# A post-norm attention and feed-forward layer on one core: the second batch's input and projections move ahead of the first row maxima, the schedule of a slot is shifted, and three queues are reordered

## The chip, the cores and the metric

One core of one Trainium2 chip runs the whole program. The metric is the device time of one execution in microseconds (us), the median of the runs. The engines are PE (TensorE matmuls), ACT (ScalarE), DVE (VectorE), POOL (GpSimd) and SP (SyncE), which here only issues transfers. "SPq" and "ACTq" are the transfers that SP and ACT issue.

## The reference, cut to what matters

```python
x = inputs                                   # [16 batches, 512 rows, 256], float32
q, k, v = x @ Wq + bq, x @ Wk + bk, x @ Wv + bv           # 16 heads of 16
scores = q @ k.T / sqrt(16) + slope[head] * (column - row terms)
ctx    = softmax(scores) @ v
x = layernorm(x + ctx @ Wo + bo)
h = gelu(x @ W1[7] + b1[7])                  # 256 -> 1024
x = layernorm(x + (h @ W2[7] + b2[7]) * softmax(x @ Wr.T)[:, 7])   # 1024 -> 256
```

The reference's position term is `bias = alibi_slopes(H)[:, None, None] * rel` with `rel = pos[None, :] - pos[None, :].T`.

## The kernel before, in words

The kernel has two parts. The first does attention for all 16 batches, the second the feed-forward layer.

**Slots and ticks.** Attention runs in slots s = -1 to 15 (FIRST is -1, LAST is 15), one for each batch and one ahead. Each slot has 64 ticks u (`STEPS`), unrolled in the same order on each engine. In tick u of slot s:

- PE multiplies scores for the exponential of batch s (`scores_for_exp`, L613 to L623), ACT takes the exponential into `probs` (L880), and every four ticks PE multiplies probabilities by values (L632).
- In every second tick PE multiplies the scores once more for row maxima (`scores_for_max`, L651), and DVE reduces them (L1035), 32 pairs for each batch. `MAX_FROM` is the tick from which they belong to batch s + 1: the first 25 of a batch run in ticks 14 to 62 of the slot ahead of it, the other 7 in ticks 0 to 12 of its own.
- At the ticks named in `USES` PE fills the one side bank `ps_side`: values ("v"), output projection ("wo"), projections of q and k for batch s + 2 ("proj" 0 to 3), and the turned row maxima ("nm" 0 and 1). A projection is filled in two parts, the first four ticks earlier. ACT and DVE read each in the same tick. The next fill waits until the bank is read (`side_read`).

**Precision.** Each float32 factor is split into a high and a low part, and products are sums of three matmuls.

**The way of q and k.** A projection (half f of the heads, k = 0 for q, 1 for k) is read by ACT and DVE into `q_parts` or `k_parts`, stored to DRAM by two transfers (`save`, L433), and loaded back as stacked rows into `qs` or `ks` by six transfers (`load_stack`, L390), which wait until both stores have landed. The negated row maxima of a half go from `m_parts` by four small transfers into rows of `qs` (`maxima`, L445). In tick 0 (half 0) and tick 32 (half 1) of its slot PE waits for them (`m_landed`, L619), and nothing that stands behind this wait on PE can pass it.

**SP's queue.** SP carries out one list in order, written out by hand in `slot` (L494 to L543). The tail of a slot's list is, in the kernel before: store k half 0 of batch s + 2, load q half 0, row maxima half 0 of batch s + 1, move context of group 2 (`move`, L459 and L461), load k half 0, store q half 0's successor (q of half 1). An instruction that waits holds up all behind it.

**The start.** Batch 0 is projected ahead of the slots (`first_projections`), its stacks are loaded in two column ranges (`first_landed`) from SP (q) and ACT (k). Batch 1 is projected within slot -1, at the ticks of `SECOND_AT`, into four different banks (`ps_second`); its input is split by ACT (high, L900) and POOL (low, L1315).

**The end.** In the last slot of the feed-forward part DVE runs for each of four row tiles: `epilogue` (L1169 to L1182), then waits for POOL's reciprocal deviation (L1352, L1354), then `f_normalise_last` (L1198), and SP stores the tile (L595).

Of the kernel before, what the change touches and what calls it, by code (L numbers as in the profile page):

```python
# [15 lines left out]
CH = DIM // P  # L16
# [25 lines left out]
MAX_FROM = 14  # L42

USES = ((7, "v", 0), (15, "v", 1), (19, "wo", 0), (23, "nm", 1), (31, "proj", 0),
        (35, "wo", 1), (43, "proj", 1), (47, "nm", 0), (55, "proj", 2), (63, "proj", 3),
# [22 lines left out]
SECOND_AT = {31: (0, 0), 35: (0, 1), 39: (1, 0), 43: (1, 1), 47: (2, 0), 51: (2, 1), 55: (3, 0), 59: (3, 1)}  # L68
# [18 lines left out]
def within(s, lo, hi):  # L87

    return lo <= s <= hi
# [49 lines left out]
def layers(nc, io, y1, out, q_parts_dram, k_parts_dram, rows_dram, inv_dram):  # L139
    with ExitStack() as ctx:  # L140
# [192 lines left out]
        ps_second = [ps_side, ps_exp[0], ps_exp[1], ps_pv]  # L333
# [31 lines left out]
        def has_a(s):  # L365
            return within(s, -1, BATCH - 3)
# [28 lines left out]
        def _(sync):  # L395
# [39 lines left out]
            def load(a, e, f, columns=range(PAIRS // CH), signal=None, which=(0, 1)):  # L435
                for k in which:
                    load_stack(sync, k, a, e, f, columns, signal)
# [56 lines left out]
            def slot(s, e):  # L494
# [34 lines left out]
                if has_a(s):  # L529
                    save(s + 2, 0, 1)  # L530

                    wait(sync, exp_full, s * STEPS + STEPS // 2)
                    if s != FIRST:
                        load(s + 2, e, 0, which=(0,))
                if within(s, -1, BATCH - 2):
                    maxima(s, 1 - e, 0)
                if has_e(s):
                    move(s, 2)
                if has_a(s):
                    load(s + 2, e, 0, which=(0, 1) if s == FIRST else (1,))  # L540
                    save(s + 2, 1, 0)
                if s == BATCH - 2:
                    load_first_rows()  # L543

            sync.wait_ge(rows_in, 16)
            bias_rows(0)
            save(0, 0, 0)
# [3 lines left out]
            sync.wait_ge(xt_low, 2)  # L551
            sync.dma_start(xt[:], xt_view[1]).then_inc(x_in, 16)
            save(0, 1, 0)
            save(0, 1, 1)
            load(0, 0, 0, (2, 3), first_landed[1], which=(0,))
# [46 lines left out]
        def _(pe):  # L602
# [52 lines left out]
            def second_projection(i, c):  # L655

                if (i, c) == (0, 0):
                    pe.wait_ge(xt_low, 4)
                if (i, c) == (1, 0):
                    pe.wait_ge(first_values, 2)  # L660
                if (i, c) == (3, 0):
                    pe.wait_ge(bo_ready, 1)
                k, f = i % 2, i // 2
                at = slice(f * P, (f + 1) * P)
                out = ps_second[i][:]
                nc.tensor.matmul(out, w_hi[:, k, c, at], xt_hi[:, c], start=c == 0, stop=False)
                nc.tensor.matmul(out, w_hi[:, k, c, at], xt_lo[:, c], start=False, stop=False)
                last = nc.tensor.matmul(out, w_lo[:, k, c, at], xt_hi[:, c], start=False, stop=c == CH - 1)
                if c == CH - 1:
                    last.then_inc(second_full, 1)  # L670
# [71 lines left out]
            def slot(s, e):  # L742
                if s == 0:
                    pe.wait_ge(vo_lo, 2)
                    pe.wait_ge(second_read, 3)
                for u in range(STEPS):
                    if s == 0 and u == 4:
                        pe.wait_ge(second_read, 4)
# [92 lines left out]
            values_bias()  # L841
            pe.wait_ge(ident_in, 16)
# [29 lines left out]
        def _(act):  # L872
# [21 lines left out]
            def input_high(i, b):  # L894
                if i == 0:
                    act.wait_ge(x_in, b * 16 + 16)

                    if b > 1:
                        act.wait_ge(side_full, used(b - 2, "v", 1))
                nc.scalar.activation(xt_hi[:, i], xt[:, i], ACT.Copy).then_inc(xt_high, 1)  # L900
# [44 lines left out]
            def slot(s, e):  # L945
                for u in range(STEPS):
# [15 lines left out]
                    if s == FIRST and u in SECOND_AT and SECOND_AT[u][1]:  # L962
                        second_projection(SECOND_AT[u][0])
                    if u in HIGH_AT and has_a(s):
                        input_high(HIGH_AT[u], s + 2)
# [11 lines left out]
            first_value(1)  # L977
            weight_high(3)
            load_stack(act, 1, 0, 0, 0, (2, 3), first_landed[1])
            load_stack(act, 1, 0, 0, 1)  # L980
            slots(act, slot)
# [28 lines left out]
        def _(dve):  # L1010
# [104 lines left out]
            def slot(s, e):  # L1115
                for u in range(STEPS):
                    for a, n in max_at(s, u):
                        row_max(a, n)
                    if s == FIRST and u - 1 in SECOND_AT and SECOND_AT[u - 1][1]:
                        second_projection(SECOND_AT[u - 1][0])  # L1120
# [33 lines left out]
            for c in range(CH):  # L1154
                nc.vector.tensor_copy(bv_cols[:, c], bv[:, c:c + 1].to_broadcast([P, P])).then_inc(bv_wide, 1)
            dve.wait_ge(bo_full, 1)
            nc.vector.tensor_tensor(bo[:], ps_pv[:, 0:DIM], bo[:], ALU.add).then_inc(bo_ready, 1)
            slots(dve, slot)
# [53 lines left out]
            def f_slot(s, e, has_n, has_f):  # L1212
# [20 lines left out]
                for i in range(HC):  # L1233
# [36 lines left out]
                    if has_f and i in EPILOGUE_BEHIND:  # L1270
                        if not has_n:
                            f_normalise_last(EPILOGUE_BEHIND.index(i))
                        epilogue(s, e, EPILOGUE_BEHIND.index(i) + 1)
# [8 lines left out]
        def _(pool):  # L1282
# [28 lines left out]


            for i in range(CH):
                pool.wait_ge(xt_high, 2 + i + 1)
                nc.gpsimd.tensor_tensor(xt_lo[:, i], xt[:, i], xt_hi[:, i].bitcast(F32), ALU.subtract).then_inc(xt_low, 1)  # L1315
# [99 lines left out]
```

## Time and profile before

| What | us |
|---|---|
| median of 3 runs (1327.32 to 1327.86) | 1327.34 |
| the profiled execution, its own time | 1328.92 |
| its span, from first to last instruction | 1327.1 |
| PE busy in the span | 1280.0 |
| DVE busy | 1035.7 |
| ACT busy | 840.2 |
| POOL busy | 248.5 |

The trace's times run from the start of the span. Slot -1 lies at about 27 to 60 us, slot 0 begins at about 60 us, each further slot takes about 53 us, the last attention slot ends at about 908 us, and the feed-forward part fills the rest. The granted TensorE clock is a share of 2.4 GHz: 1.00 is 2.4, 0.50 is 1.2 GHz. A "DMA share" is the mean busy share of 16 DMA engines, and can come out over 1.

### The profile page before, as it was taken

The numbers are of one execution on the slowest core, as the hardware profiler recorded it, in microseconds if no ns is written. First come the engines' busy times: TensorE is split into PE (matmuls) and PEld (weight loads), VectorE is DVE, ScalarE is ACT, GpSimd is POOL, SyncE is SP. The second block draws the span as 40 slices with busy tenths as digits, with TensorE's granted clock in tenths as the row PEclk, the third lists the DMA queues.
The fourth block names the chain that finished last, engine by engine and source line by source line (L and its number), as shares of the span: only waits on it lengthen the run. The fifth ranks groups of instructions, "written<-read, shape, count | busy, mean of one in ns | idle before, by whom it ended". The sixth has DMA issues, their size and how long they took to land.

```text
span 1327.1 us, 23184 instructions
## 1 busy us (share of the span) xinstructions
PE 1280.0 (96%) x8071; PEld 754.3 (57%) x8071; DVE 1035.7 (78%) x1537; ACT 840.2 (63%) x1491; POOL 248.5 (19%) x207
## 2 busy tenths in 40 slices
PE   4899999999999999999999999898999999999997
PEld 3434343444444444444434444346899999999996
DVE  5878888888889888888898888854956656656655
ACT  2178888787787887877878878776333333333331
POOL 0000102112021021120210211213422222222222
PEclk8699999999999999999999999999999999999999
DMA  7856758758677677686766865723121211211220
GB/s 205 137 120 129 155 107 186 157 114 191 127 163 148 128 185 153 121 192 128 161 150 122 182 147 116 197 63 86 47 84 48 91 51 47 78 64 47 64 79 32
DMA packets 119108, 159.30 MB, mean 120 GB/s; under 512 B 20536, under 2 KB 64968, under 8 KB 118984
## 3 DMA queue, kind: packets, MB, share of 16 engines
q1 hardware_dynamic: 117968, 156.64, 51.8%
q10 hardware_dynamic: 1056, 1.57, 0.7%
q8 instruction: 48, 0.79, 0.3%
q14 instruction: 36, 0.29, 0.1%
HBM read 97.34 MB, written 50.99 MB: 112 GB/s over the span
## 4 chain that ended last, share of the span: by engine, by line
PE 89%; DVE 6%; ACT 2%; DMA 1%; issue 1%; POOL 0%; ACTq 0%; SPq 0%; POOLq 0%; DVEq 0%
PE ps_exp L622 19%; PE ps_pv L632 18%; PE ps_max L812 13%; PE ps_max L835 13%; PE ps_max L651 7%; PE ps_side L680 4%; PE ps_side L608 4%; DVE mx L1035 3%; PE ps_side L609 2%; PE ps_side L610 2%; PE ps_side L682 2%; PE ps_side L681 2%; PE ps_side L715 1%; PE ps_pv L793 1%; PE ps_exp L778 1%
## 5 line engine op out<-in xcount | busy, mean ns | idle before, releaser
L1035 DVE TENSOR_REDUCE mx<-ps_max 128x2 f32<-128x1024 f32 x512 | 615.7, 1218 | 73.2 <-PE ps_max L651 71.7
L880 ACT ACTIVATE probs<-ps_exp 128x512 f32<-128x512 f32 x1024 | 556.1, 596 | 163.4 <-PE ps_exp L622 160.6
L622 PE MATMUL ps_exp<-qs,ks 52*128 52x512 f32 x1024 | 384.3, 453 | 5.9 <-ACT probs L880 5.9
L651 PE MATMUL ps_max<-ks,qs 50*128 50x512 f32 x1024 | 373.2, 460 | 13.5 <-DMA ks<-k_parts_dram 7.7
L622 PEld LDWEIGHTS ps_exp<-qs,ks 52*128 52x128 f32 x1024 | 158.7, 185 | 296.6 <-ACT probs L880 256.5
L632 PE MATMUL ps_pv<-probs,vals 128*32 128x512 f32 x2048 | 273.6, 606 | 1.1 <-ACT probs L880 1.1
L1000 ACT ACTIVATE act_out<-ps_max,b 128x512 f32<-128x512 f32 x128 | 88.1, 691 | 175.5 <-PE ps_max L812 173.3
L835 PE MATMUL ps_max<-w,h_hi 128*128 128x256 f32 x1024 | 191.8, 287 | 0.3 <-DVE h_lo L1239 0.2
L812 PE MATMUL ps_max<-xt_hi,w 128*128 128x512 f32 x512 | 182.4, 401 | 2.6 <-DVE xt_lo L1219 2.6
L835 PEld LDWEIGHTS ps_max<-w,h_hi 128*128 128x128 f32 x1024 | 161.1, 190 | 4.5 <-DVE ffn L1169 0.5
L651 PEld LDWEIGHTS ps_max<-ks,qs 50*128 50x128 f32 x1024 | 149.0, 190 | 25.4 <-DVE mx L1035 15.2
L835 PE MATMUL ps_max<-w,h_lo 128*128 128x256 f32 x512 | 144.8, 283 | 0.0
L1236 DVE CAST h_hi<-act_out 128x512 fp32r<-128x512 f32 x128 | 56.5, 444 | 101.8 <-ACT act_out L1000 101.8
L1306 POOL TENSOR_TENSOR ctx_rows<-ctx_rows,inv_wide 128x1024 f32<-128x1024 f32 x16 | 37.9, 2370 | 474.1 <-DMA inv_wide<-inv_dram 474.1
L1338 POOL TENSOR_TENSOR h_lo<-act_out,h_hi 128x512 fp32r<-128x512 f32 x64 | 83.1, 1298 | 223.8 <-DVE h_hi L1236 223.8
L812 PEld LDWEIGHTS ps_max<-xt_hi,w 128*128 128x128 f32 x512 | 96.7, 189 | 22.4 <-issue 3.4
L812 PE MATMUL ps_max<-xt_lo,w 128*128 128x512 f32 x256 | 100.6, 393 | 0.0
L835 PEld LDWEIGHTS ps_max<-w,h_lo 128*128 128x128 f32 x512 | 97.2, 190 | 0.0
L632 PEld LDWEIGHTS ps_pv<-probs,vals 128*32 128x32 f32 x2048 | 40.3, 108 | 90.9 <-issue 77.0
L1310 POOL TENSOR_TENSOR ct_lo<-ctx_rows,ct_hi 128x512 fp32r<-128x512 f32 x32 | 41.5, 1297 | 173.9 <-ACT ct_hi L892 173.9
L680 PE MATMUL ps_side<-xt_hi,w_hi 128*128 128x512 f32 x112 | 56.3, 502 | 0.0
L1000 ACT ACT_TABLE_LOAD x16 | 20.5, 1283 | 52.7 <-PE ps_max L812 52.7
(142 smaller groups left out, 1475.8 us busy)
## 6 DMA issues: line engine op xcount, KB each, us to landing
qs<-q_parts_dram SPq DMA_DIRECT2D x186, 128.0 KB, 4.5
ks<-k_parts_dram SPq DMA_DIRECT2D x180, 128.0 KB, 4.3
q_parts_dram<-q_parts SPq DMA_DIRECT2D x64, 256.0 KB, 5.4
k_parts_dram<-k_parts SPq DMA_DIRECT2D x64, 256.0 KB, 3.4
rows_to_turn<-attn_out SPq DMA_DIRECT2D x18, 512.0 KB, 4.7
xt<-in_inputs_turned SPq DMA_DIRECT2D x16, 512.0 KB, 6.3
ctx_rows<-ctx_t SPq DMA_DIRECT2D x256, 32.0 KB
inv_wide<-inv_dram SPq DMA_DIRECT2D x32, 256.0 KB
```

Of the source, the lines that this page charges most:

```text
L608: nc.tensor.matmul(out, l_hi, r_hi, start=i == 0, stop=False)
L622: nc.tensor.matmul(ps_exp[u % 2][:], ks[e][low:low + ROWS_EXP, c, kt * P:(kt + 1) * P], qs[e][low:low + ROWS_EXP, c, :], start=True, stop= ...
L632: last = nc.tensor.matmul(ps_pv[32 * j:32 * j + 32, :], vals[e][:, kt, 4 * g + j, :], probs[:, 4 * (tick % 2) + j, :], start=kt == 0, stop ...
L651: last = nc.tensor.matmul(ps_max[n % 2][:, odd, :], qs[e][low:low + ROWS_MAX, c, qt * P:(qt + 1) * P], ks[e][low:low + ROWS_MAX, c, :], st ...
L680: nc.tensor.matmul(ps_side[:], w_hi[:, k, part, at], xt_hi[:, part], start=part == 0, stop=False)
L812: last = nc.tensor.matmul(bank, l[:, c, i * P:(i + 1) * P], r[:, c, :], start=c == 0 and k == 0, stop=c == CH - 1 and k == 2)
L835: last = nc.tensor.matmul(ps_2[t % 2][:, t // 2, :], l[e][:, c, ts], r[:, c, :], start=c == 0 and l is h_hi and r is w2_hi, stop=c == HC - ...
L880: nc.scalar.activation(probs[:, u % 8, :], ps_exp[u % 2][:], ACT.Exp).then_inc(exp_done, 1)
L1000: nc.scalar.activation(act_out[:, i % 4, :], bank, ACT.Gelu, bias=b1[:, i:i + 1]).then_inc(f1_act, 1)
L1035: nc.vector.tensor_reduce(mx[:, c // 4, qt, :].rearrange("p (o c) -> p o c", o=2)[:, :, c % 4:c % 4 + 1], ps_max[n % 2][:], AX_X, ALU.max) ...
L1236: nc.vector.tensor_copy(h_hi[1 - e][:, i, :], act_out[:, i % 4, :]).then_inc(h_high, 1)
L1338: nc.gpsimd.tensor_tensor(h_lo[1 - e][:, i, :], act_out[:, i % 4, :], h_hi[1 - e][:, i, :].bitcast(F32), ALU.subtract).then_inc(h_low[0], 1)
```

## The change

It has five parts, all in the order of work; the arithmetic is the same.

1. The input of batch 1 is loaded ahead of the first stores. DVE now splits it (high and low), and POOL no longer does. PE multiplies projections 0 and 1 of batch 1 ahead of the slots, ACT and DVE read them there. Projections 2 and 3 are multiplied in ticks 20 to 26 of slot -1, and DVE reads them in ticks 52 and 54.
2. SP waits until the first column range of batch 0 has landed (`first_landed[0]`) before it issues the second range, and the stores of half 1 come behind that.
3. `MAX_FROM` goes from 14 to 20: 22 of 32 row maxima run in the slot ahead, 10 in the batch's own. "nm" 0 moves from tick 47 to 55, "proj" 2 from 55 to 51.
4. In SP's list the loads of q and k of half 0 stand together, ahead of `move(s, 2)` and of the store of q half 1, and the row maxima of half 0 stand behind all of them.
5. In the last feed-forward slot DVE runs `epilogue` of the next tile ahead of `f_normalise_last` of this one.

```diff
-MAX_FROM = 14
+MAX_FROM = 20
-        (35, "wo", 1), (43, "proj", 1), (47, "nm", 0), (55, "proj", 2), (63, "proj", 3),
+        (35, "wo", 1), (43, "proj", 1), (51, "proj", 2), (55, "nm", 0), (63, "proj", 3),
-SECOND_AT = {31: (0, 0), 35: (0, 1), 39: (1, 0), 43: (1, 1), 47: (2, 0), 51: (2, 1), 55: (3, 0), 59: (3, 1)}
+SECOND_AT = {20: (2, 0), 22: (2, 1), 24: (3, 0), 26: (3, 1)}
+SECOND_READ_AT = {52: 2, 54: 3}
-        ps_second = [ps_side, ps_exp[0], ps_exp[1], ps_pv]
+        ps_second = [ps_side, ps_pv, ps_exp[0], ps_exp[1]]
 # SP, slot
                     wait(sync, exp_full, s * STEPS + STEPS // 2)
-                    if s != FIRST:
-                        load(s + 2, e, 0, which=(0,))
-                if within(s, -1, BATCH - 2):
-                    maxima(s, 1 - e, 0)
+                    load(s + 2, e, 0)
                 if has_e(s):
                     move(s, 2)
                 if has_a(s):
-                    load(s + 2, e, 0, which=(0, 1) if s == FIRST else (1,))
                     save(s + 2, 1, 0)
+                if within(s, -1, BATCH - 2):
+                    maxima(s, 1 - e, 0)
 # SP, start
             bias_rows(0)
+            sync.wait_ge(xt_low, 2)
+            sync.dma_start(xt[:], xt_view[1]).then_inc(x_in, 16)
             save(0, 0, 0)
             save(0, 0, 1)
             load(0, 0, 0, (0, 1), first_landed[0], which=(0,))
-            sync.wait_ge(xt_low, 2)
-            sync.dma_start(xt[:], xt_view[1]).then_inc(x_in, 16)
+            sync.wait_ge(first_landed[0], LOADS)
+            load(0, 0, 0, (2, 3), first_landed[1], which=(0,))
             save(0, 1, 0)
             save(0, 1, 1)
-            load(0, 0, 0, (2, 3), first_landed[1], which=(0,))
             load(0, 0, 1, which=(0,))
 # PE, start
             values_bias()
+            for i in range(2):
+                for c in range(CH):
+                    second_projection(i, c)
 # ACT, start
             first_value(1)
+            second_projection(0)
+            second_projection(1)
+            load_stack(act, 1, 0, 0, 0, (2, 3), first_landed[1])
             weight_high(3)
-            load_stack(act, 1, 0, 0, 0, (2, 3), first_landed[1])
             load_stack(act, 1, 0, 0, 1)
+            second_projection(2)
+            second_projection(3)
 # DVE, start
+            dve.wait_ge(x_in, 16 * 2)
+            dve.wait_ge(first_full, 6)
+            for i in range(CH):
+                nc.vector.tensor_copy(xt_hi[:, i], xt[:, i]).then_inc(xt_high, 1)
+                input_low(i, 1)
             dve.wait_ge(bo_full, 1)
             nc.vector.tensor_tensor(bo[:], ps_pv[:, 0:DIM], bo[:], ALU.add).then_inc(bo_ready, 1)
+            second_projection(0)
+            second_projection(1)
 # DVE, last feed-forward slot
                     if has_f and i in EPILOGUE_BEHIND:
+                        epilogue(s, e, EPILOGUE_BEHIND.index(i) + 1)
                         if not has_n:
                             f_normalise_last(EPILOGUE_BEHIND.index(i))
-                        epilogue(s, e, EPILOGUE_BEHIND.index(i) + 1)
 # POOL, start: the two subtractions for xt_lo of batch 1 are gone
```

## Rows read from the trace of the kernel before

**Rows 1.** Stretches: from:to and length, each engine's busy us, clock, DMA share, GB/s.

```profile
300.00:900.00 600.00, 591.37 (x3738) 255.66 (x3736) 522.55 (x611) 480.55 (x898) 99.95 (x70) 1.00 0.68 148
```

**Rows 2.** Waits of PE and PEld, 100 to 900 us: total, times, longest.

```profile
PE ps_side L715 <- DVE mx L1035: 6.3, 14, 0.5
PEld ps_exp L622 <- DMA qs<-m_parts: 1.3, 2, 0.9
```

**Rows 3.** Timeline of SP at the ends of three slots: start, length, issues.

```profile
100.69 1.07 SPq L433 DMA_DIRECT2D k_parts_dram<-k_parts  x2
...
113.22 0.84 SPq L433 DMA_DIRECT2D q_parts_dram<-q_parts  x2
...
524.48 1.06 SPq L433 DMA_DIRECT2D k_parts_dram<-k_parts  x2
526.71 2.67 SPq L390 DMA_DIRECT2D qs<-q_parts_dram  x6
...
535.17 2.79 SPq L390 DMA_DIRECT2D ks<-k_parts_dram  x6
538.05 0.84 SPq L433 DMA_DIRECT2D q_parts_dram<-q_parts  x2
...
790.32 1.06 SPq L433 DMA_DIRECT2D k_parts_dram<-k_parts  x2
...
804.07 0.84 SPq L433 DMA_DIRECT2D q_parts_dram<-q_parts  x2
```

**Rows 4.** Timeline of PE: the first score matmul of the next slot.

```profile
539.94 0.50 PE L622 MATMUL ps_exp<-qs,ks 52*128 52x512 f32 x1
```

**Rows 5.** Row maxima's transfers on idle DMA engines: SP, PEld, and the stretch.

```profile
827.10 2.49 SPq L445 DMA_DIRECT2D qs<-m_parts  x4
831.73 0.18 PEld L622 LDWEIGHTS ps_exp<-qs,ks 52*128 52x128 f32 x1 [0.94 <-DMA qs<-m_parts]
827.00:830.00 3.00, 2.55 (x24) 0.93 (x16) 3.00 (x4) 2.23 (x5) 0.00 (x0) 1.00 0.03 8
```

**Rows 6.** Stretches: a stack load, then stores; PE after a wait (timeline, stretch).

```profile
643.00:648.00 5.00, 5.00 (x34) 1.72 (x33) 4.13 (x5) 4.41 (x9) 2.40 (x3) 1.00 1.08 155
648.00:650.00 2.00, 2.00 (x18) 1.39 (x14) 2.00 (x4) 1.58 (x4) 0.00 (x0) 1.00 1.01 362
908.24 1.07 PE L632 MATMUL ps_pv<-probs,vals 128*32 128x512 f32 x8 [1.10 <-ACT probs L880]
910.00:914.00 4.00, 3.80 (x16) 3.65 (x17) 0.81 (x2) 3.71 (x5) 0.05 (x1) 0.57 0.16 35
```

**Rows 7.** The start: timeline, a piece of the chain that ended last, a stretch.

```profile
18.11 2.77 ACTq L390 DMA_DIRECT2D ks<-k_parts_dram  x6
26.89 1.22 PE L651 MATMUL ps_max<-ks,qs 50*128 50x512 f32 x4 [7.35 <-DMA ks<-k_parts_dram]
27.72 8.02 DVE mx L1035 x7
60.09 0.19 PEld L622 LDWEIGHTS ps_exp<-qs,ks 52*128 52x128 f32 x1
20.00:46.00 26.00, 15.82 (x40) 7.17 (x41) 16.90 (x17) 3.44 (x6) 3.76 (x3) 0.55 1.07 202
```

**Rows 8.** Timeline of slot 15: DVE splits weights, PE turns the last maxima.

```profile
871.01 2.29 DVE L1082 TENSOR_TENSOR w<-w_raw,w 128x2048 fp32r<-128x2048 f32 x1
875.94 0.60 PE L715 MATMUL ps_side<-ident,mx 128*8 128x128 f32 x4
```

**Rows 9.** Timeline of the end: PE's last matmul, DVE's last tile.

```profile
1318.77 0.28 PE L835 MATMUL ps_max<-w,h_lo 128*128 128x256 f32 x1
1321.76 0.42 DVE L1169 TENSOR_TENSOR ffn<-ps_max,b 128x256 f32<-128x256 f32 x1
1323.31 0.18 DVE L1182 BATCH_NORM_AGGREGATE f_moments<-f_stats 128x2 f32<-128x6 f32 x1
1324.57 0.41 DVE L1198 TENSOR_SCALAR f_out<-f_out,f_moments,f_rstd 128x256 f32<-128x256 f32 x1 [1.08 <-POOL f_rstd L1354]
```

More of the change, by code:

```diff
@@ L655, in second_projection @@
             def second_projection(i, c):
-                if (i, c) == (0, 0):
-                    pe.wait_ge(xt_low, 4)
+                if i == 0:
+                    pe.wait_ge(xt_low, 3 + c)
                 if (i, c) == (1, 0):
+                    pe.wait_ge(bo_ready, 1)
+                if (i, c) == (2, 0):
                     pe.wait_ge(first_values, 2)
-                if (i, c) == (3, 0):
-                    pe.wait_ge(bo_ready, 1)
                 k, f = i % 2, i // 2
@@ L744, in slot @@
                     pe.wait_ge(vo_lo, 2)
-                    pe.wait_ge(second_read, 3)
+                    pe.wait_ge(second_read, 4)
                 for u in range(STEPS):
-                    if s == 0 and u == 4:
-                        pe.wait_ge(second_read, 4)
                     if has_e(s):
@@ L896, in input_high @@
                     act.wait_ge(x_in, b * 16 + 16)
-                    if b > 1:
+                    if b > 0:
                         act.wait_ge(side_full, used(b - 2, "v", 1))
@@ L961, in slot @@
                         context_high(1, s - 1)
-                    if s == FIRST and u in SECOND_AT and SECOND_AT[u][1]:
-                        second_projection(SECOND_AT[u][0])
-                    if u in HIGH_AT and has_a(s):
+                    if u in HIGH_AT and has_a(s) and s != FIRST:
                         input_high(HIGH_AT[u], s + 2)
@@ L1118, in slot @@
                         row_max(a, n)
-                    if s == FIRST and u - 1 in SECOND_AT and SECOND_AT[u - 1][1]:
-                        second_projection(SECOND_AT[u - 1][0])
+                    if s == FIRST and u in SECOND_READ_AT:
+                        second_projection(SECOND_READ_AT[u])
                     for kind, i in uses_at(s, u):
@@ L1310, in context_low @@
                 nc.gpsimd.tensor_tensor(ct_lo[:, i], ctx_rows[:, w % 2, i], ct_hi[:, i].bitcast(F32), ALU.subtract).then_inc(ct_low, 1)
-            for i in range(CH):
-                pool.wait_ge(xt_high, 2 + i + 1)
-                nc.gpsimd.tensor_tensor(xt_lo[:, i], xt[:, i], xt_hi[:, i].bitcast(F32), ALU.subtract).then_inc(xt_low, 1)
             def slot(s, e):
```

## The prediction, made before the change was run

> **What bounds the kernel now.** I read the page first (PE busy 1280.0 of 1327.1 us), then the stretches. In the middle of attention PE is busy 591.4 of 600 us at the full 2.4 GHz [rows 1]: what delays PE there is lost, what relieves another engine is worth nothing. Then PE's waits between 100 and 900 us. Two matter. In 14 slots PE waits 0.45 us for DVE ahead of turning the row maxima (nm 0, tick 47), 6.3 us in all; and PEld waited twice, 1.3 us in all, for the row maxima's transfers [rows 2]. So these transfers are already only just in time at tick 32, nine ticks behind their nm 1 in tick 23. The change puts nm 0 nine ticks ahead of its own deadline too (55 to 64), so SP's timeline came next [rows 3, 4], then the start and the end. The start is not PE's: it waits 7.35 us for the first stack, then DVE sets the pace, 8.02 us for 7 maxima, 1.15 each [rows 7]. The end is DVE's: PE's last matmul starts at 1318.77, DVE's last instruction at 1324.57 [rows 9].
>
> **Parts 3 and 4, slots 0 to 13.** The gain: at tick 55 the maxima that nm 0 needs (up to the one of tick 50) are five ticks old, not three, so the 0.45 us goes: up to 6.3 us. What is late next is the maxima's way into `qs`. They are now the last of SP's list, so SP must first issue everything the list holds. Take the slot whose k store is issued at 524.48. SP starts the q load at 526.71, and after that q load, maxima, move, k load and q store follow each other nearly without gaps until 538.05 + 0.84 = 538.89 [rows 3]. The change keeps these instructions and permutes them, so the last of them, now a maxima transfer, ends its issue at about 538.9 again, unless something waits. Nothing should: nm 0 is read by DVE some 5 us ahead of the slot's end, where SP is still about 2.5 us from its turn. How long from there to landing? At 827.10 + 2.49 = 829.59 SP had issued four of them on idle DMA engines (share 0.03), and PEld was released at 831.73: 2.14 us [rows 5]. So the data are there at 541.0, where PE started the next slot at 539.94 [rows 4]: 1.10 us late against the kernel before, with the 0.45 us already swallowed.
>
> I did this for all 14 slots; the first and the last of them stand beside the middle one [rows 3]. The k store's issue comes 539.94 - 524.48 = 15.46 us ahead of the next slot's start. First: 113.22 + 0.84 + 2.14 - 100.69 - 15.46 = 0.05 us late; last: 804.07 + 0.84 + 2.14 - 790.32 - 15.46 = 1.27. The mean of the 14 is 1.1 (from k store to q load 1.5, from there to the end 12.9). PE is in order, and its slot begins with this wait (L619); behind it stand all scores, maxima and fills, so ACT and DVE starve with it: 14 x 1.1 = **+15.6 us**. It isn't absorbed, as SP's list in the next slot is paced by that slot's own tick 43.
>
> Bounds. Below: if the transfers were in time everywhere, PE gets its 6.3 us back, less 0.1 per slot as ACT has both a context copy and a projection in tick 51: -5. Above: the two loads now stand behind each other, 12 x 128 KB, 1.57 MB. A stack load moves at 155 GB/s, stores at 362 [rows 6]. From 633 us in the slot of 630.86, that is 10.1 us for the loads, 1.4 for the store of 0.5 MB, near 645.5, only then the maxima's rows: much the same as the issue bound. If the backlog also slows SP's issue, 0.5 us more per slot: +23. A PE stall over 1 us can cost its clock: behind a wait of 1.10 us ahead of 908.24 and another soon after, the grant was 0.57 from 910 to 914 [rows 6]. Where that happened in some slots it would be 1 to 2 us each; up to +35. I take the rows' mean.
>
> The Trainium skill ("DMA: Bandwidth & Descriptors", section "Anatomy of one DMA") puts a transfer's fixed cost at about 2.0 us, measured on the GpSimd path. The row has 0.6 of issue plus 2.14, 2.7 us; by the page the lateness would be 0.7 us less, 14 x 0.4 = about 6 us in place of 15.6.
>
> **Parts 1 and 2, the start.** The input's transfer and 1 MB of stores no longer mix with the first stacks, whose last load ACT has issued at 18.11 + 2.77 = 20.9; with 2.1 of landing they are there at 23 us rather than just before 26.89. PE multiplies the second batch's two projections meanwhile, until about 23; ACT (0.7) and DVE (0.75) read the last by about 24.8, and DVE reduces from there rather than from 27.72 [rows 7]. DVE's work until nm 0 is read is 18 maxima (20.6), two projection reads and the nm (1.9) and about 1.5 of hiccups: 48.8. If the maxima then went out at once, slot 0 would begin at 48.8 + 2.5 + 2.1 = 53.4, not at 60.09: -6.7 us. But in slot -1 too they now stand behind the loads of batch 1 and the q store. Count bytes: behind the first range come 0.8 (second range), 1.0 (stores), 1.6 (half 1), 0.2, 0.5 (third input), 1.0 (batch 1's stores): 5.2 MB. At the 202 GB/s of the stretch 20 to 46, in which the DMA engines were full [rows 7], that is 26 us, to 49; then 1.6 MB at 155 GB/s, 10, and 0.5 at 362, 1.4 [rows 6]: 60.6, and landing, 61 to 62. DVE is done long before that. I take **+1 us**, bounds -7 (queue no limit) and +4.
>
> The DVE splits (two casts, two subtractions, about 2.2 us) lie where DVE waited for PE and the stack; POOL's two are off the path before and after. Fewer maxima in slot -1 (3 x 1.15 us of DVE) is inside the 53.4; without the queue it would count.
>
> **Slot 15.** The three maxima that left slot -1 end up here. PE has room, ACT sets the pace. But DVE now has maxima at ticks 14, 16, 18 around the weight splits: from 871.01 one maximum, another, the split of 2.29, the reciprocal 0.5, a maximum, the side read 0.7: 871.0 + 3 x 1.15 + 2.3 + 0.5 + 0.7 = 877.9, and PE, which turns the maxima at 875.94 [rows 8], waits for it. **+1.9 us**, bounds 0 (if PE and ACT catch up) and 3.
>
> **Part 5, the end.** For each tile DVE runs the epilogue (1321.76 to 1323.49, 1.73), idles 1.08 for POOL, normalises [rows 9]: 3.16 us a tile, while PE needs 2.9. With the order turned, POOL's 1.1 lies under the next epilogue, so DVE is no longer behind: PE's last matmul would start about 0.3 earlier, at 1318.5, the last epilogue run from 1318.7 to 1320.4, then another tile's normalise beside POOL's work, the last normalise at 1321.5 in place of 1324.57: **-3.1 us**, bounds -2.5 and -3.4.
>
> **Sum.** 1 + 15.6 + 1.9 - 3.1 = +15.4 us against the profiled execution's own 1328.9, or 1344.3; that one is 1.6 above the median of the runs shown, 1327.3, to which the forecast is made: **1342.7 us**, 1.2% slower.
>
> **Rivals.**
> A. The row maxima are in time. For it: SP's issue times vary (12.2 to 14.7 us for the same list over the 14 slots), and may shrink once the neighbours change; the first slot is only 0.05 late. Against: even 12.2 us leaves no slack, and a landing of 2.14 us was on idle engines. Then -5 in the slots, +1 to -7 at the start, 1.9 - 3.1: 1322, down to 1314. This is the other side. It decides at 1.1 us a slot: from 15.6 us less, that is when SP is done 1.1 us earlier or landing takes 1.0, the change is even.
> B. Late, but about half: SP's list loses its waits for ring space; 0.4 us a slot, 6 us, and the start as computed: 1333. For it: in 5 of 14 slots the q load began 0.7 to 1.2 us behind the store's issue, for reasons that the new order may dissolve.
> C. The stall takes the clock with it, or the backlog slows the issues: 0.5 to 1.4 us more a slot, 1350 to 1362. For it: the fall behind 908 us. Against: the 14 waits of 0.45 us left the middle at 1.00 [rows 1, 2], and one stall a slot is short beside 50 busy us.
> D. The start gives its 6.7 us as meant and the slots are late: 1335. For it: DVE's sum; against: the byte count.
>
> **How the numbers follow.** Forecast 0.43, B 0.10, C 0.15, D 0.08, A 0.20, and 0.04 that gains and stalls cancel. Within 0.2% (2.7 us, about what a measurement of this kernel tells from no change) I put 0.06; faster 0.20; slower 0.74. The range reaches to A's upper end and into C: 1322 to 1356; the likeliest alone is 1336 to 1350.
>
> **What would show it.** In the slots: PE's waits with "DMA qs<-m_parts" ahead of L622 in each of 14 slots, about 1.6 us each as the 0.45 of L715 is gone; slot length 54.3 instead of 53.2; SP's four L445 issues ending within 2 us of the next slot's first score. At the start: the first L651 near 24 us, the first L622 near 61 with PE idle for some us ahead of it. In slot 15: L715 waiting for DVE. At the end: PE's last matmul to span's end 2.8 us shorter. The forecast is wrong if the last L445 of a slot is issued more than 2.2 us ahead of the next L622.

## The result, and the profile after

| What | before | after |
|---|---|---|
| median, us (5 runs each, side by side) | 1327.34 (1325.10 to 1329.98) | 1399.92 (1392.60 to 1407.69) |
| ratio after : before, 95% interval | | 1.0546 [1.0522, 1.0570] |
| the profiled execution's own time | 1328.92 | 1392.6 |
| its span | 1327.1 | 1390.8 |
| PE busy | 1280.0 | 1302.0 |
| mean granted clock over the span | 0.982 | 0.962 |

The change costs 5.5%, where 1.2% had been forecast and 1356 us was the upper end. The profiled execution is the quickest of the five, so its 63.7 us of longer span explain most, not all, of the 72.6 us between the medians. In all that follows a ratio leaves out executions over 1.5% above the quickest of the same kernel (slow ones), while medians and ranges keep them.

From the two pages: the shares in the chain that ended last, before and then changed, and the changed kernel's row of the score matmuls (busy us, mean ns, idle before them and what ended most of it):

```profile
PE 89%; DVE 6%; ACT 2%; DMA 1%; issue 1%; POOL 0%; ACTq 0%; SPq 0%; POOLq 0%; DVEq 0%
...
PE 73%; DMA 10%; SPq 10%; DVE 4%; issue 2%; ACT 2%; POOL 0%; ACTq 0%; POOLq 0%; DVEq 0%
...
L624 PE MATMUL ps_exp<-qs,ks 52*128 52x512 f32 x1024 | 397.6, 465 | 53.4 <-DMA qs<-m_parts 47.3
```

PE is still the bound for 73% of the span, but 20% of it, where it was 1%, now hang on SP's issues and on transfers. The waits of PE from 60 to 1000 us in the changed kernel (total us, times, longest), where the kernel before has [rows 2]:

```profile
PE ps_exp L624 <- DMA qs<-m_parts: 47.3, 15, 9.3
PE ps_exp L624 <- ACT probs L883: 6.0, 15, 0.5
PE ps_side L717 <- DVE res L1065: 1.0, 1, 1.0
```

The 14 waits of 0.45 us for DVE are gone, as intended. In their place PE waits for the row maxima's transfers at the start of all of slots 0 to 14. PE's timeline, the first score matmul of slots 0, 1, 4, 6, 7, 8 and 14 (start, us, what, idle before it and who ended it):

```profile
70.14 0.76 PE L624 MATMUL ps_exp<-qs,ks 52*128 52x512 f32 x1 [9.27 <-DMA qs<-m_parts]
...
125.63 0.50 PE L624 MATMUL ps_exp<-qs,ks 52*128 52x512 f32 x1 [1.01 <-DMA qs<-m_parts]
...
290.84 0.50 PE L624 MATMUL ps_exp<-qs,ks 52*128 52x512 f32 x1 [1.06 <-DMA qs<-m_parts]
...
404.49 0.50 PE L624 MATMUL ps_exp<-qs,ks 52*128 52x512 f32 x1 [1.30 <-DMA qs<-m_parts]
...
462.32 0.79 PE L624 MATMUL ps_exp<-qs,ks 52*128 52x512 f32 x1 [4.98 <-DMA qs<-m_parts]
...
521.94 0.50 PE L624 MATMUL ps_exp<-qs,ks 52*128 52x512 f32 x1 [2.60 <-DMA qs<-m_parts]
...
870.72 0.50 PE L624 MATMUL ps_exp<-qs,ks 52*128 52x512 f32 x1 [2.29 <-DMA qs<-m_parts]
```

The 14 waits ahead of slots 1 to 14 run from 1.01 to 4.98 us and sum to 38.1, 2.7 each. SP's timeline ahead of the one of 4.98, where the kernel before has the middle block of [rows 3]:

```profile
444.42 3.66 SPq L392 DMA_DIRECT2D qs<-q_parts_dram  x6
448.18 2.71 SPq L392 DMA_DIRECT2D ks<-k_parts_dram  x6
451.00 2.67 SPq L461 DMA_DIRECT2D ctx_rows<-ctx_t  x4
453.71 0.60 SPq L463 DMA_DIRECT2D sums<-ctx_t  x1
454.41 0.92 SPq L435 DMA_DIRECT2D q_parts_dram<-q_parts  x2
455.38 2.51 SPq L447 DMA_DIRECT2D qs<-m_parts  x4
```

SP has issued the last of the maxima's transfers at 457.89, and PE starts on them at 462.3, 4.4 us later. What happens in between is in the stretches of the same kernel (length, busy us of PE, PEld, DVE, ACT, POOL, then clock, DMA share, GB/s):

```profile
60.00:871.00 811.00, 761.74 (x4652) 329.09 (x4654) 660.96 (x740) 597.21 (x1116) 108.97 (x75) 0.95 0.68 137
...
179.00:182.00 3.00, 2.50 (x17) 0.92 (x18) 1.28 (x2) 1.38 (x3) 0.00 (x0) 1.00 0.34 128
182.00:185.00 3.00, 3.00 (x22) 1.35 (x22) 2.39 (x2) 2.44 (x6) 0.00 (x0) 1.00 0.05 11
...
404.00:409.00 5.00, 4.51 (x34) 1.98 (x34) 4.21 (x6) 3.34 (x7) 0.00 (x0) 1.00 0.30 108
...
450.00:453.00 3.00, 3.00 (x22) 1.16 (x21) 3.00 (x4) 2.49 (x6) 0.00 (x0) 1.00 1.10 130
456.00:459.00 3.00, 1.34 (x7) 0.48 (x3) 2.02 (x3) 1.77 (x3) 0.52 (x1) 1.00 1.06 142
459.00:462.00 3.00, 0.00 (x0) 0.00 (x0) 0.00 (x0) 0.00 (x0) 0.00 (x0) 0.92 0.89 318
464.00:470.00 6.00, 6.00 (x26) 2.55 (x22) 3.35 (x5) 2.92 (x6) 0.00 (x0) 0.50 0.05 12
...
523.00:525.00 2.00, 2.00 (x12) 0.50 (x4) 1.58 (x3) 0.63 (x3) 0.00 (x0) 0.50 0.00 1
```

At 450 to 459 the 16 DMA engines are full at 130 to 142 GB/s, which is the rate of the stack loads; only from 459 do they move 318, which is that of stores. So the 1.57 MB of loads issued from 444.4 keep the DMA engines until about 459, and only then come the q store and the maxima's rows. The 3 us at 318 GB/s are 0.95 MB, more than the q store's 0.52: the k store that SP issued behind the maxima, at 458.14, also moves in this time. From 459 to 462 no compute engine does anything. And behind the stall the matmuls run at half the clock: the first takes 0.79 us, not 0.50, and from 464 to 470 the grant is 0.50 (1.2 GHz).

The same matmuls (4652) of slots 0 to 13 cost 761.7 us of PE here; in the kernel before this stretch reads as follows, with the first score matmuls of its slots 0 and 14:

```profile
60.34 0.62 PE L622 MATMUL ps_exp<-qs,ks 52*128 52x512 f32 x1
...
805.78 0.50 PE L622 MATMUL ps_exp<-qs,ks 52*128 52x512 f32 x1
...
60.00:806.00 746.00, 737.30 (x4652) 318.12 (x4654) 658.82 (x739) 598.81 (x1116) 108.59 (x75) 0.99 0.71 148
```

So the clock cost 24.4 us of PE. The span, from these rows:

| Part | worked out | us |
|---|---|---|
| up to slot 0 | 70.14 - 60.34 | +9.8 |
| slots 0 to 13 | (870.72 - 70.14) - (805.78 - 60.34) | +55.1 |
| of it, stalls less the 0.45s that went | 38.1 - 6.3 | +31.8 |
| of it, PE at the lower clock | 761.7 - 737.3 | +24.4 |
| slot 14 to the end of the span | rest | -1.2 |

The two inner terms sum to 56.2, 1.1 more than the measured 55.1.

### The profile page after: what moved, and what is told of

Same layout as the page of the kernel before. It is cut to its first block, busy times and chain, and to the rows that moved or that the text cites. A ratio compares the mean times of both kernels' runs of the same rounds, so it can differ in the third digit from the quotient of the medians.

```text
span 1390.8 us, 23185 instructions
## 1 busy us (share of the span) xinstructions
PE 1302.0 (94%) x8071; PEld 763.2 (55%) x8071; DVE 1036.7 (75%) x1541; ACT 836.6 (60%) x1489; POOL 246.6 (18%) x205
## 3 DMA queue, kind: packets, MB, share of 16 engines
q10 hardware_dynamic: 1056, 1.57, 0.8%
## 4 chain that ended last, share of the span: by engine, by line
PE 73%; DMA 10%; SPq 10%; DVE 4%; issue 2%; ACT 2%; POOL 0%; ACTq 0%; POOLq 0%; DVEq 0%
PE ps_pv L634 14%; PE ps_exp L624 14%; PE ps_max L812 13%; PE ps_max L835 12%; PE ps_max L653 5%; DMA qs<-m_parts 4%; DMA k_parts_dram<-k_parts 4%; SPq L392 4%; PE ps_side L610 3%; SPq L461 2%; PE ps_side L611 2%; PE ps_side L612 2%; SPq L447 2%; PE ps_side L682 2%; DMA q_parts_dram<-q_parts 1%
## 5 line engine op out<-in xcount | busy, mean ns | idle before, releaser
L624 PE MATMUL ps_exp<-qs,ks 52*128 52x512 f32 x1024 | 397.6, 465 | 53.4 <-DMA qs<-m_parts 47.3
L653 PE MATMUL ps_max<-ks,qs 50*128 50x512 f32 x1024 | 383.4, 468 | 14.7 <-DVE mx L1040 7.7
L624 PEld LDWEIGHTS ps_exp<-qs,ks 52*128 52x128 f32 x1024 | 163.6, 190 | 357.8 <-ACT probs L883 249.8
L634 PE MATMUL ps_pv<-probs,vals 128*32 128x512 f32 x2048 | 283.3, 626 | 1.1 <-ACT probs L883 1.1
L653 PEld LDWEIGHTS ps_max<-ks,qs 50*128 50x128 f32 x1024 | 153.1, 194 | 24.6 <-DVE mx L1040 14.7
```

The source lines that it names most:

```text
L624: nc.tensor.matmul(ps_exp[u % 2][:], ks[e][low:low + ROWS_EXP, c, kt * P:(kt + 1) * P], qs[e][low:low + ROWS_EXP, c, :], start=True, stop= ...
L634: last = nc.tensor.matmul(ps_pv[32 * j:32 * j + 32, :], vals[e][:, kt, 4 * g + j, :], probs[:, 4 * (tick % 2) + j, :], start=kt == 0, stop ...
L653: last = nc.tensor.matmul(ps_max[n % 2][:, odd, :], qs[e][low:low + ROWS_MAX, c, qt * P:(qt + 1) * P], ks[e][low:low + ROWS_MAX, c, :], st ...
```

## The experiments

Each was run in three rounds beside the kernel before on the same chip. "Before" means the kernel before, "changed" the changed kernel.

### 1. Which part costs it

**e1_tail_only**: before with part 5.

```diff
+                        epilogue(s, e, EPILOGUE_BEHIND.index(i) + 1)
                         if not has_n:
                             f_normalise_last(EPILOGUE_BEHIND.index(i))
-                        epilogue(s, e, EPILOGUE_BEHIND.index(i) + 1)
```

> The kernel before with part 5 alone (next tile's epilogue ahead of this tile's normalise in the last feed-forward slot). My theory: DVE's last instruction comes 3.0 us earlier relative to the last slot's first epilogue, 1324.3 us. Rival: the gain seen in the changed kernel's trace is an effect of its other timing there and PE's end sets the time: 1327 us.

Measured: 1324.02 us, ratio 0.9977 [0.9967, 0.9987]: by the ratio 3.1 us less.

**e4_ticks_only**: before with part 3.

```diff
-MAX_FROM = 14
+MAX_FROM = 20
-(47, "nm", 0), (55, "proj", 2)
+(51, "proj", 2), (55, "nm", 0)
```

> The kernel before with part 3 alone: MAX_FROM 20, nm 0 in tick 55, proj 2 in tick 51; SP's list as before (maxima behind the q load, ahead of move, k load and q store). Theory: the maxima go out as soon as nm 0 is read, on nearly idle DMA engines, and land about 0.5 us ahead of the next slot; the 0.45 us of PE's wait goes: 1320 to 1323 us. Rival: nine ticks are too few in any order, or move, k load and q store, held up behind the waiting maxima, come late in their turn: over 1335 us.

Measured: 1323.43 us, 0.9969 [0.9959, 0.9978]. The later "nm" 0 by itself is harmless: with only the q load ahead of them, the maxima are there in time, and the 0.45 us waits go.

**e5_start_only**: before with parts 1 and 2. The other engines' lines of part 1 are in too; projections 2 and 3 of batch 1 stand in ticks 14 to 20, not 20 to 26, as the maxima start at tick 14 here. SP's part, cut:

```diff
             bias_rows(0)
+            sync.wait_ge(xt_low, 2)
+            sync.dma_start(xt[:], xt_view[1]).then_inc(x_in, 16)
             save(0, 0, 0)
...
+            sync.wait_ge(first_landed[0], LOADS)
+            load(0, 0, 0, (2, 3), first_landed[1], which=(0,))
             save(0, 1, 0)
```

> The kernel before with parts 1 and 2 alone (batch 1's input and first two projections in front, second range of the first stacks issued only when the first has landed; projections 2 and 3 in the first ticks of the maxima; ticks and SP's list of the slots as before). Theory: the input ahead of the first stores delays them and thereby the first stacks, so the first maximum is no earlier (28 us instead of 26.9), and the gate makes half 1's stack late (52 instead of 48 us), behind which 9 maxima of 1.15 us still stand: first score of slot 0 at 63 to 64 us instead of 60.1, total 1331 us. Rival (my forecast's view, the start gains where no queue stands in the way): 1321 to 1325 us.

Measured: 1327.98 us, 1.0011 [1.0001, 1.0021]. Neither the loss that I expected nor the gain of the rival. Slot 0 starts at 61.33, 1.0 us later than before. Parts 1 and 2 alone are worth about nothing, a little to the slow side.

**e9_list_only**: before with part 4, the row maxima at the end of SP's list.

```diff
+                    load(s + 2, e, 0)
                 if has_e(s):
                     move(s, 2)
                 if has_a(s):
                     save(s + 2, 1, 0)
+                if within(s, -1, BATCH - 2):
+                    maxima(s, 1 - e, 0)
```

> The kernel before with part 4 alone (the row maxima of half 0 last in SP's list, behind both loads, the context and the store of q half 1); MAX_FROM 14 and nm 0 at tick 47 stay. If the list's order is the cause and the ticks are not: as slow as the changed kernel or slower, since here proj 2 is read four ticks later and the store and the maxima wait for it, 1385 to 1410, with a wait of 2 to 5 us ahead of L622 in most slots and slot 0 not before 65. The rival, that the order harms only together with the late nm 0: 1330 or less.

Measured: 1394.49 us, 1.0470 [1.0421, 1.0519]. Part 4 alone, with "nm" 0 at its old tick 47, is nearly the whole loss: 66 us over the runs beside it. Its waits of PE from 60 us:

```profile
PE ps_exp L620 <- DMA qs<-m_parts: 41.1, 15, 5.4
```

### 2. What in part 4: the place in SP's list, or the bytes ahead

The prediction's sum went by SP's issue: the maxima are last, so they are late. The rival is that they are late because the DMA engines still hold two stack loads. The next runs set the one against the other.

**e3_half_bytes**: changed, with the same instructions in the same order, but the loads of half 0 fetch two of their four columns from slot 0 on. The stacks then keep old data in the other two, so the output isn't the reference's.

```diff
-                    load(s + 2, e, 0)
+                    load(s + 2, e, 0, range(PAIRS // CH) if s == FIRST else range(2))
```

> The changed kernel, but from slot 0 on the q and k loads of half 0 fetch only 2 of 4 head-pair columns each (the others keep old data): the same number of issues in the same order, 0.8 MB less to move. Theory 'time to issue SP's list' (my forecast's sum): issue times stay, so the lateness stays as it is measured in the changed kernel, about 1395 us. Theory 'backlog on the DMA engines': the transfers land 2.1 us behind the last issue instead of up to 4.8; stalls fall to my forecast's 1.1 + 0.45 us a slot or less, the clock stays up, about 1352 us; if SP's issues were also held back by the backlog, lower still, 1340.

Measured: 1341.97 us, 1.0141 [1.0093, 1.0189]. PE's waits from 60 us (total, times, longest), SP's timeline ahead of one slot, the score matmul behind it, and the stretch of slots 0 to 13:

```profile
PE ps_exp L624 <- DMA qs<-m_parts: 15.4, 11, 8.9
...
424.99 4.05 SPq L392 DMA_DIRECT2D qs<-q_parts_dram  x6
429.09 2.75 SPq L392 DMA_DIRECT2D ks<-k_parts_dram  x6
...
436.26 2.51 SPq L447 DMA_DIRECT2D qs<-m_parts  x4
...
440.07 0.50 PE L624 MATMUL ps_exp<-qs,ks 52*128 52x512 f32 x1 [1.00 <-DMA qs<-m_parts]
...
60.00:814.00 754.00, 737.96 (x4648) 319.70 (x4648) 655.98 (x737) 596.17 (x1116) 108.82 (x75) 0.99 0.55 132
```

SP's issues are as late as in the changed kernel: the last maxima transfer is out at 438.77, 0.3 us ahead of where PE could have started (439.07). But it lands 1.3 us later, not 4.4. Of 15.4 us of waits 8.9 are slot 0's, whose loads were left whole; ten others sum to 6.5, in place of 38.1 for fourteen, and the mean clock is 0.980. PE is busy for 738.0 us in slots 0 to 13 (4648 matmuls), 0.7 over the kernel before, and these slots take 746.6 us (67.74 to 814.29), 1.1 over it. So of 31.8 + 24.4 us nearly all goes with half of the bytes. What SP's order costs by itself is those 6.5 us, about what the lost 0.45 us waits give. The loads' own times from issue to landing say the same. Changed kernel from 440 to 470 us, then this one from 424 to 441 (KB each, median us):

```profile
ks<-k_parts_dram SPq DMA_DIRECT2D x6, 128.0 KB, 8.1
...
ks<-k_parts_dram SPq DMA_DIRECT2D x6, 64.0 KB, 2.2
```

The profiled execution is the quickest of four; the others end 4 to 18 us later, so its stalls are at the lower end.

**e2_k_load_behind**: changed, with the k load behind the maxima; they are still behind the q load, the context and the q store.

```diff
-                    load(s + 2, e, 0)
+                    if s != FIRST:
+                        load(s + 2, e, 0, which=(0,))
                 if has_e(s):
                     move(s, 2)
                 if has_a(s):
                     save(s + 2, 1, 0)
                 if within(s, -1, BATCH - 2):
                     maxima(s, 1 - e, 0)
+                if has_a(s):
+                    load(s + 2, e, 0, which=(0, 1) if s == FIRST else (1,))
```

> The changed kernel with one transposition in SP's list: the load of k (in slot -1 of q and k) stands behind the row maxima, the rest as changed. Backlog theory (the maxima wait behind 12 stack transfers, in SP's list and on the DMA engines): SP is done with the maxima 2.8 us earlier, with only the q store just ahead of them; the waits for qs<-m_parts nearly vanish (under 5 us in all), and with them the clock drops; slot length 52.8 us; about 1325 us, with what remains at the start. Rival (the late tick 55 of nm 0 is the cause, wherever SP's list has the load): waits stay over 30 us, about 1385 us.

Measured: 1321.83 us, 0.9960 [0.9947, 0.9973], with 1.2 us of waits for the maxima in all and a mean clock of 0.982. SP's timeline in this kernel:

```profile
521.88 2.66 SPq L392 DMA_DIRECT2D qs<-q_parts_dram  x6
...
530.49 2.51 SPq L447 DMA_DIRECT2D qs<-m_parts  x4
533.04 3.00 SPq L392 DMA_DIRECT2D ks<-k_parts_dram  x6
```

Moving the k load behind the maxima (in slot -1 both loads) turns a loss of 5.5% into a gain of 0.4%. It takes away issue time and bytes at once, so it sizes the remedy and doesn't choose between the two.

**e10_loads_together**: before, with the k load directly behind the q load, ahead of the maxima.

```diff
-                        load(s + 2, e, 0, which=(0,))
+                        load(s + 2, e, 0)
                 if within(s, -1, BATCH - 2):
                     maxima(s, 1 - e, 0)
                 if has_e(s):
                     move(s, 2)
                 if has_a(s):
-                    load(s + 2, e, 0, which=(0, 1) if s == FIRST else (1,))
+                    if s == FIRST:
+                        load(s + 2, e, 0)
                     save(s + 2, 1, 0)
```

> The kernel before with one transfer moved: the k load of half 0 directly behind the q load, ahead of the row maxima, the context and the store; all else as before, nm 0 at tick 47. The maxima's issue then ends about 2.8 us later than before, and 1.57 MB, not 0.79, move ahead of them; 9 ticks (7.5 us) of more time than in the changed kernel are there, so about 5 us of them are eaten. Expected: 1327 to 1332, at most a few waits of under 1 us ahead of L622. If the bytes ahead of them delay them by all of 10 us from the last load's issue on: 1345 or more.

Measured: 1347.64 us (1337.45 to 1360.71), 1.0151 [1.0134, 1.0168]. My figure of 1327 to 1332 was wrong, and the second case, the one of all the bytes, was near. Its profiled execution is the slowest of the six, so its waits are at the upper end, and it is read for the order of events. SP's timeline, the first score matmul, and the stretches:

```profile
707.36 2.66 SPq L390 DMA_DIRECT2D qs<-q_parts_dram  x6
711.40 2.85 SPq L390 DMA_DIRECT2D ks<-k_parts_dram  x6
714.29 2.51 SPq L445 DMA_DIRECT2D qs<-m_parts  x4
...
723.27 0.79 PE L623 MATMUL ps_exp<-qs,ks 52*128 52x512 f32 x1 [2.56 <-DMA qs<-m_parts]
...
714.00:716.00 2.00, 2.00 (x16) 0.61 (x15) 1.60 (x3) 1.89 (x4) 0.00 (x0) 1.00 1.09 134
718.00:720.00 2.00, 2.00 (x15) 0.72 (x14) 1.54 (x3) 1.48 (x3) 1.85 (x2) 1.00 1.12 143
722.00:724.00 2.00, 0.73 (x4) 0.50 (x4) 0.22 (x1) 0.00 (x0) 0.00 (x0) 0.81 1.02 358
```

Here SP is through with the maxima at 716.80, some 4 us ahead of the time at which PE could have begun (723.27 - 2.56 = 720.71), and they still land 6.5 us later. An estimate as for a queue: 1.57 MB at 134 GB/s are 11.7 us; from 710, when the q load's last issue is out and the DMA engines drop towards the loads' rate, that is 721.7, and with the 1.3 us of landing 723.0. Measured 723.3. The start at 710 is a reading of the rates, good to about 1 us.

This is how the Trainium skill puts it too ("DMA: Bandwidth & Descriptors", section "Queues, rings and completion order"): each DMA engine consumes the descriptors of a ring in ring order. By that rule, a DMA engine comes to its share of four transfers of 8 KB only behind its share of the twelve of 128 KB that the same queue issued ahead of them, and the traces agree, with 6.5 us here against 1.3 in e3_half_bytes. It is an order of starting: the rate of stores (358 GB/s) from 722, ahead of PE's start, is that of stores issued behind the maxima, at 720.10 and later.

### 3. The start

**e8_slot_minus_1_free**: changed, but in slot -1 alone both loads stand behind the maxima.

```diff
-                    load(s + 2, e, 0)
+                    if s != FIRST:
+                        load(s + 2, e, 0)
 ...
                     maxima(s, 1 - e, 0)
+                if s == FIRST:
+                    load(s + 2, e, 0)
```

> The changed kernel, but in slot -1 alone the q and k loads of batch 1 stand behind the row maxima of batch 0. Theory: slot 0 begins at 60.5 instead of 70.1 us, and the stalls of 1 to 5 us in slots 1 to 14 with their clock drops stay: 9.6 us less than the changed kernel, about 1390 us. Rival (the late start of slot 0 carries the stalls of the later slots with it): they go as well, under 1350 us.

Measured: 1389.84 us (1376.85 to 1401.94), 1.0439 [1.0358, 1.0520]. Slot 0 starts:

```profile
59.91 0.76 PE L627 MATMUL ps_exp<-qs,ks 52*128 52x512 f32 x1 [0.88 <-DMA qs<-m_parts]
```

That is 10.2 us earlier than in the changed kernel and 0.4 earlier than before. So the changed kernel's 10 us at the start are part 4 again. The stalls of the later slots stay (38.8 us in 15).

**e6_gate_undone**: e2_k_load_behind without part 2, SP not waiting for the first column range.

```diff
             load(0, 0, 0, (0, 1), first_landed[0], which=(0,))
-            sync.wait_ge(first_landed[0], LOADS)
-            load(0, 0, 0, (2, 3), first_landed[1], which=(0,))
             save(0, 1, 0)
             save(0, 1, 1)
+            load(0, 0, 0, (2, 3), first_landed[1], which=(0,))
```

> The kernel of the second experiment (changed, maxima ahead of the k load) with part 2 undone: SP issues the stores of half 1 and then the second range behind the first range at once, without waiting for it. If the gate makes half 1's stack late, PE's wait for it near 51.4 us goes (at most 0.5 us left) and slot 0 starts at about 59 us instead of 60.5: 1320 us. If the gate is what keeps the first stacks early, the first maximum moves 2 us back and the sum is the same or worse: 1322 to 1324 us.

Measured: 1318.52 us (1317.51 to 1320.42), 0.9934 [0.9917, 0.9950]. Slot 0 starts at 58.68; in e2_k_load_behind it was 60.52. The gate costs some 2 us, and without it this is the quickest kernel of the study, 8.6 us quicker than the runs of before beside it.

**e7_ticks_and_tail**: before with parts 3 and 5, no more.

```diff
-MAX_FROM = 14
+MAX_FROM = 20
-(47, "nm", 0), (55, "proj", 2)
+(51, "proj", 2), (55, "nm", 0)
+                        epilogue(s, e, EPILOGUE_BEHIND.index(i) + 1)
                         if not has_n:
                             f_normalise_last(EPILOGUE_BEHIND.index(i))
-                        epilogue(s, e, EPILOGUE_BEHIND.index(i) + 1)
```

> The kernel before with parts 3 and 5: if the two gains add, 1327.7 - 4.3 - 3.7 = 1319.7 us, the best so far; if the start of slot -1 or the last slot hides one of them, 1322 us.

Measured: 1320.80 us, 0.9943 [0.9922, 0.9963]. The gains of the two parts add up (0.0031 + 0.0023 against 0.0057). Its interval overlaps that of e6_gate_undone, so which of the two is quicker isn't settled.

## Why the prediction missed, step by step

The direction and the place were right, the size was not: +15.4 us foretold, +63.7 in the profiled execution. By its own terms:

**Slots 0 to 13: +15.6 against +55.1. This is the step that failed**, in two places.

The first is the landing, and with it the sentence on bytes. "How long from there to landing?" was answered by 2.14 us from a place with idle DMA engines [rows 5]. Idle, it is even less: 1.30 us in e3_half_bytes. (That row's place was not idle to its end: SP issued a k load right behind, at 829.63, and from 831 to 832 the DMA share was 1.05.) In the changed kernel the time from the last L447 issue's end to PE's start was 1.3 to 4.8 us, 3.2 in the mean, while SP's list ended where it had been computed: from the q load's start to the end of the maxima 13.1 us in the mean (13.5 in the slot shown), 12.9 foretold. The issue's end lay 0.45 us ahead of the time at which PE could have started, 0.59 foretold. I had the queue in hand: 10.1 us for the loads, 1.4 for the store, "near 645.5, only then the maxima's rows: much the same as the issue bound". That line has four faults. Its terms sum to 644.5, not 645.5. It took the loads at 155 GB/s, the mean of 643 to 648 [rows 6]; this stretch splits into 182 up to 645 and 137 from 645 to 647, and in the backlog loads run at 130 to 142. It added neither the context's rows nor what is still moving ahead of the loads (in the slot shown, the k store issued at 442.11), nor the landing. And having found the end of the backlog and that of the issue about equal, it went on with a landing taken without a backlog. The upper bound was then built on a slower issue, where the list took 0.2 us more in the mean, and not on the backlog. The stalls came to 38.1 us where 14 x (1.1 + 0.45) = 21.7 was foretold; 14 x (3.17 - 2.14) = 14.4 of the 16.4 us between them are landing.

The second is the clock: 24.4 us, priced at nothing in the forecast and at "1 to 2 us each; up to +35" in the bounds and rival C. Measured over 14 slots it is 1.7 us each. Rival C (1350 to 1362, chance 0.15) had the mechanism right, and even it was too small, as it had 0.5 to 1.4 us a slot for stall and clock together; the rows give 55.1 / 14 - 1.1 = 2.8. "Against" it I had put that the waits of 0.45 us leave the clock alone. True, and it says nothing on one of 2.5.

**The 0.45 us waits: right.** All 14 are gone, 6.3 us, and e4_ticks_only shows the gain by itself.

**The start: +1 against +9.8.** The forecast had two lines. The first, DVE's chain, was to bring slot 0 to 53.4 if the maxima went out at once. In e8_slot_minus_1_free they do, and slot 0 starts at 59.91: that gain of 6.7 us failed, and e5_start_only, with parts 1 and 2 alone, has 61.33. The second line, the maxima behind the loads of batch 1, was to give 61 to 62. It set the time, as the text had it, but its numbers were low. From the chain that ended last in the changed kernel, 8 to 71 us (start, length, what):

```profile
15.88 5.73 DMA k_parts_dram<-k_parts
...
38.91 15.98 DMA q_parts_dram<-q_parts
...
63.80 6.21 DMA qs<-m_parts
70.14 0.78 PE ps_exp L624
```

The first stores of batch 1 landed at 54.9, not at 49, and the maxima were out at 64.4 and took 5.8 us more. I read the first as in part the work of the gate, behind which SP issued the half-1 stores only at 31.15; e6_gate_undone gives back about 2 us, and the rest stays open. The first maximum of PE came at 28.31, not at 24, and 1.4 us later than before [rows 7]. DVE's earlier start didn't come: its read for the first k store ended 1.1 us later than before, and the store landed 5.7 us behind it, 2.4 more than before. The 512 KB input is issued ahead of it now; that it is the cause was not tested by itself.

**Slot 15: +1.9 against a wait of 1.0** (PE waits 0.96 us at its L717 for DVE): the sign and the place were right, the size was half.

**The end: -3.1 against -3.0, right.** From the last slot's first L1182 to its last L1211 it is 9.35 us, where it was 12.31 (first L1169 to last L1198). DVE's timeline in the changed kernel, where before has [rows 9]:

```profile
1385.43 0.42 DVE L1182 TENSOR_TENSOR ffn<-ps_max,b 128x256 f32<-128x256 f32 x1 [0.84 <-PE ps_max L835]
...
1387.09 0.38 DVE L1211 TENSOR_SCALAR f_out<-f_out,f_moments,f_rstd 128x256 f32<-128x256 f32 x1
1388.26 0.41 DVE L1211 TENSOR_SCALAR f_out<-f_out,f_moments,f_rstd 128x256 f32<-128x256 f32 x1 [0.79 <-POOL f_rstd L1363]
```

DVE now waits for PE ahead of the last epilogue, so it is no longer behind, and of POOL's waits one is left. e1_tail_only gives the 3.1 us alone.

**The test that the prediction set itself** ("wrong if the last L445 of a slot is issued more than 2.2 us ahead of the next L622") came out against it in 10 of 14 slots, counted from the end of the issue: 3.08 to 4.84 us. It was meant to find maxima that are in time. It found transfers that take longer, which the text had not thought of as the other way to fail it.

**What stays open.** No run issues the maxima from another engine's queue. So that the bytes ahead make them late is shown, but whether it is by their place in SP's queue or by the load on the DMA engines as such is inferred from the order of events. Of the slots' excess, e3_half_bytes takes away stalls and clock together, so the 24.4 us of clock are attributed by PE's busy time, not by a run that has the stall and keeps the clock. Which slots lose the clock isn't told by the length of the wait alone (last section).

## What to carry to other kernels

In this kernel a small transfer that PE waits for came late by what the queue had to move ahead of it. Before putting it behind a load, add up the bytes in flight, at the rate of the slowest kind (2 KB rows to 16 partitions went at 130 to 142 GB/s, stores at 318 to 362), and add the landing (1.3 us here): the issue times on SP show none of this. An order of issue that is equal in length isn't equal in time. And where the engine that waits is PE, a stall of some us is to be priced with the clock behind it: here 38.1 us of stall brought 24.4 more.

## What the runs showed of the hardware

- **Landing.** On idle DMA engines, four SP transfers of 8 KB were seen by PE 1.30 to 1.33 us behind the end of the last issue, in 10 of 10 slots of e3_half_bytes. Behind two stack loads it was up to 4.8 us ahead of slots 1 to 14 of the changed kernel, 5.8 ahead of its slot 0, and up to 7.4 in e10_loads_together.
- **The clock by the length of the wait.** In the changed kernel, waits of 1.01, 1.06, 1.25 and 1.30 us left the grant at 1.00 (404 to 409 us: 1.00, DMA share 0.30). Behind waits of 2.39 us (346 us) and 4.98 us (462 us) the first matmul takes 0.79 us in place of 0.50, which is the lower level. Behind 2.60 us (521.94) it takes 0.50, and the grant is down only at 523 to 525 (0.50). Behind 2.56 us at 179.50 it is 1.00 from 179 to 185. So of two waits of the same length one cost the clock and one didn't, and what else decides was not tried. In all, behind nine of the ten waits of 2.3 to 5.0 us the grant was 0.50 in some stretch of the next 4 us.
- **Spread.** The kernels with such stalls vary by more than the others: 1392.6 to 1407.7 us, 1376.9 to 1401.9 (e8), 1382.6 to 1395.8 (e9), 1337.5 to 1360.7 (e10) and 1335.4 to 1353.7 (e3), where those without stay within 2 to 7. Such kernels aren't timed to 0.3%. That the clock behind single waits makes the spread is argued, not tested.
